# First attention: each unit's maximum written negated by one VectorE instruction, the scores' scale moved into the key masks

**Profiler page.** How to read it: one execution, slowest core, us unless ns; L and a number is a source line. 1 busy time by engine, 2 the same in 40 slices (tenths; PEclk the granted TensorE clock), 3 DMA queues, 4 the chain that set the end, 5 groups by cost and what they waited for, 6 DMA issues and landing times. The chain is left out here.

```text
span 1519.4 us, 22022 instructions
## 1 busy us (share of the span) xinstructions
PE 1268.2 (83%) x6723; PEld 974.5 (64%) x6724; DVE 805.7 (53%) x1606; ACT 605.4 (40%) x1150; POOL 547.8 (36%) x626
## 2 busy tenths in 40 slices
PE   5789897339999999976579999999999519999996
PEld 3235344326766666643358888888888418999996
DVE  4585645552222222216257777777776166666662
ACT  2433321001112121222256666666665205665562
POOL 2110100012222222130457777777766423433321
PEclk9998887559999999986679999999999668999998
DMA  5000000842221212100001111111110324533300
GB/s 159 4 1 28 28 1 28 298 155 59 60 64 59 66 58 66 50 8 0 28 21 32 52 53 53 53 49 50 52 46 32 134 92 129 177 129 103 110 16 6
DMA packets 71625, 99.04 MB, mean 65 GB/s; under 512 B 13788, under 2 KB 58460, under 8 KB 71168
## 3 DMA queue, kind: packets, MB, share of 16 engines
q1 hardware_dynamic: 59071, 65.71, 13.0%
q0 software_dynamic: 11648, 32.14, 7.2%
q10 hardware_dynamic: 832, 0.26, 0.1%
HBM read 67.74 MB, written 31.46 MB: 65 GB/s over the span
## 5 line engine op out<-in xcount | busy, mean ns | idle before, releaser
L1498 POOL TENSOR_TENSOR a1m_rstd<-a1m_var,a1m_power 128x18 f32<-128x18 f32 x39 | 126.7, 3247 | 88.6 <-DVE a1m_var L1801 88.6
L1600 PE MATMUL a_y_ps<-a_vwo,a1m_eT 128*128 128x256 f32 x640 | 144.6, 382 | 0.0
L1127 ACT ACTIVATE e_hT<-e_hT_ps 128x512 f32<-128x512 f32 x72 | 43.2, 600 | 248.9 <-PE e_hT_ps L1083 248.8
L1105 PE MATMUL e_y_ps<-e_w,e_hT 128*128 x576 | 133.3, 385 | 0.0
L1091 PE MATMUL e_h_ps<-e_w,e_xT 128*128 x288 | 132.2, 603 | 0.9 <-ACT e_xT L1121 0.9
L1600 PEld LDWEIGHTS a_y_ps<-a_vwo,a1m_eT 128*128 128x128 f32 x640 | 120.2, 192 | 15.1
L1105 PEld LDWEIGHTS e_y_ps<-e_w,e_hT 128*128 128x128 f32 x576 | 106.6, 190 | 15.0
L1157 DVE TENSOR_TENSOR e_y<-e_y_ps,e_b_b 128x256 f32<-128x256 f32 x72 | 30.6, 425 | 143.7 <-PE e_y_ps L1105 143.7
L2017 PE MATMUL e_y_ps<-e_w_hi,e_hT_hi 128*128 128x256 f32 x320 | 92.5, 289 | 12.8 <-DVE e_hT_lo L2148 12.8
L1151 DVE TENSOR_TENSOR e_h<-e_h_ps,e_b_b 128x512 f32<-128x512 f32 x72 | 49.8, 691 | 97.5 <-PE e_h_ps L1091 97.5
L1995 POOL DMA_INDIRECT out_dram<-e_y,e_target x40 | 42.9, 1073 | 161.9 <-DVE e_y L2167 161.9
(11 more groups left out here) (276 smaller groups left out, 3078.4 us busy)
## 6 DMA issues: line engine op xcount, KB each, us to landing
x_sb<-in_L_ffn_w_dram SPq DMA_DIRECT2D x16, 1024.0 KB
y_scratch<-e_y SPq DMA_DIRECT2D x72, 128.0 KB, 1.8
xn_scratch<-a0m_xn SPq DMA_DIRECT2D x4, 1024.0 KB, 4.5
e_w<-in_L_ffn_W_dram SPq DMA_DIRECT2D x2, 2048.0 KB, 10.5
e_w<-in_L_ffn_W_dram SPq DMA_DIRECT2D x4, 1024.0 KB, 15.4
xm_scratch<-a1m_xn SPq DMA_DIRECT2D x32, 128.0 KB, 1.7
xm_scratch<-x_sb SPq DMA_DIRECT2D x32, 128.0 KB
out_dram<-x_sb SPq DMA_DIRECT2D x32, 128.0 KB
```

Of the source, the lines that this page charges most:

```text
L1105: last = pe.matmul(y_ps[:, b, 0:D], hT[:, b, j * P:(j + 1) * P], w2[:, j, es[b], :], start=(j == 0), stop=(j == HC - 1))
L1498: pool.tensor_tensor(rstd[:, b, :], var[:, b, :], power[:], ALU.pow).then_inc(rstd_ready, 1)
L1600: last = pe.matmul(y_ps[:, t % 2, 0:D], eT[:, j, :], vwo[:, n, j, :], start=(j == 0), stop=(j == JT - 1))
```

**Starting point.**

| What | Value |
|---|---|
| Median of 3 runs | 1517.28 us (1516.09 to 1518.02) |
| The profiled execution, its own time | 1521.12 us |
| Its span in the profile | 1519.4 us |
| Mean granted TensorE clock of that execution | 0.906 |
| TensorE matmul busy | 1268.2 us, 83% |
| VectorE busy | 805.7 us, 53% |
| ScalarE busy | 605.4 us, 40% |
| GpSimd busy | 547.8 us, 36% |

**Reference program.**

```python
def _L0_xattn_ref(queries, keys, values, Wq, bq, Wk, bk, Wv, bv, Wo, bo):
    ...                                    # 16 heads of 16
    q = (queries @ Wq + bq).reshape(N, L, H, D)
    k = (keys @ Wk + bk).reshape(N, S, H, D)
    v = (values @ Wv + bv).reshape(N, S, H, D)
    sm = jnp.einsum('nlhd,nshd->nlhs', q, k) / math.sqrt(D)
    sm = jax.nn.softmax(sm, axis=1)        # over the 1024 queries
    attn = jnp.einsum('nlhs,nshd->nlhd', sm, v).reshape(N, L, H * D)
    return attn @ Wo + bo
...
x = x + _L0_xattn_ref(_layernorm(x, axis=-1), ctx_1024, ctx_1024, ...)
```

**Patch.** The maximum is reduced with the option that negates it, straight into the tile that is the exponential's bias; the instruction that multiplied it by minus the scale is gone, and with it the wait between the two. The scale of the scores (0.25) is now the value of the masks by which the keys are placed, and the exponential's own scale is gone.

```diff
-                pool.memset(odd_mask[:], 1.0).then_inc(pool_chain, 1)
+                pool.memset(odd_mask[:], SCALE).then_inc(pool_chain, 1)
...
-                chain.link(dve.tensor_scalar(parity[:, 0:1], parity[:, 1:2], -1.0, 1.0, ALU.mult, ALU.add))
+                chain.link(dve.tensor_scalar(parity[:, 0:1], parity[:, 1:2], -1.0, SCALE, ALU.mult, ALU.add))
...
-            mx, nmx = sb2("mx", [P, U]), sb2("nmx", [P, U])
+            nmx = sb2("nmx", [P, U])
...
                     act.activation(e_sb[:, spot(u), :], scores[:, u % 2, :], ACT.Exp, bias=nmx[:, u:u + 1],
-                                   scale=SCALE, accum_out=sums[:, u:u + 1]).then_inc(exp_done, 1)
+                                   accum_out=sums[:, u:u + 1]).then_inc(exp_done, 1)
...
                 def unit_max(n, u):
                     dve.wait_ge(scores_done, U * n + u + 1)
-                    chain.link(dve.tensor_reduce(mx[:, u:u + 1], scores[:, u % 2, :], AX.X, ALU.max))
-                    dve.tensor_scalar(nmx[:, u:u + 1], mx[:, u:u + 1], -SCALE, None, ALU.mult).then_inc(max_ready, 1)
+                    dve.tensor_reduce(nmx[:, u:u + 1], scores[:, u % 2, :], AX.X, ALU.max, negate=True).then_inc(max_ready, 1)
...
-                program(dve, row, chain, 2 * (TB + MOMENTS_STEPS) + 2 * U + 2 * KC)
+                program(dve, row, chain, 2 * (TB + MOMENTS_STEPS) + U + 2 * KC)
```

**Outcome.** Run time stayed within half a per cent, down by 0.44%.

The changed kernel takes 1509.93 us, the median of five runs (1508.92 to 1513.71), against 1517.28 us before (1515.75 to 1518.88). The ratio is 0.9956, with a 95% interval of 0.9940 to 0.9972: it is faster by about 7 us (7.35 by the medians, 6.7 by the ratio), and the interval does not reach 1.

A forecast was written before the change was run, and what follows sets the result against it. TensorE was taken to bound the first attention; twelve waits losing 2.4 to 4.8 us, perhaps half a microsecond from shorter ones, less some met by next waits, gave 3.3 us off: 1514.0 us, range 1509.5 to 1517.8.

The forecast's parts named there:

- What bounds the stage: First attention, 33 to 250 us: TensorE bounds it, its matmuls busy 186.82 of 217 us against 132.34 for VectorE.
- What each unit gives: Each of 40 units: exponential about 0.18 us earlier after its scores, VectorE free 0.15 to 0.2 us earlier.
- The strongest way to the other side: Negating maximum 0.5 us dearer than 1.23: waits lengthen about 0.3 us each, about 1521 us; slower by over 0.2%: 0.11.
- Where the gain lands: First attention: only where TensorE stands still behind a maximum, exponential or scaled value; 3.3 us off in all.
- twelve waits of TensorE: TensorE's waits of 11.4, 2.4 (scaled values) and 5.1 us (exponential): 0.2 to 0.4 us off each, 2.4 to 4.8 together.
- another half microsecond: A few shorter waits beyond the twelve may lose this much more; the next wait may meet some of the win.

**Why the prediction held in direction and was short in size.**

The range, 1509.5 to 1517.8 us, held the measured 1509.93 us at its very edge, by 0.4 us, and that is luck. The forecast gain was 3.3 us, the measured one 7.35 us.

- **What bounds the stage: held.** TensorE was said to bound the first attention, with VectorE free for much of it. From the first scores to the last exponential TensorE's matmuls take 176.4 of 205.6 us before and 175.0 of 200.7 us after.
- **What each unit gives: held.** The exponential was to start 0.18 us earlier after its maximum, and did (1.52 us before, 1.34 us after); VectorE was to be free 0.3 to 0.4 us earlier per pair, and VectorE's next instruction behind a pair of maxima, the addition of the output projection, starts at the pair that was read 2.28 us after the pair's start where it was 2.64 us. The strongest way to the other side, a dearer negating maximum, did not come: it lasts 1219 ns where the plain one lasted 1221 ns.
- **Where the gain lands: this step failed.** The sum let twelve waits of TensorE, for scaled values and exponentials, lose 0.2 to 0.4 us each, 2.4 to 4.8 us. Those waits lost 0.5 us, 18.9 to 18.4, and with the maximum negated but the scale left where it was they were 19.4 us. What lost more were waits that the sum left to "another half microsecond": TensorE waits for VectorE's addition of the output projection, 4.6 us before, 2.6 us after, and 6.0 us with a second multiplication in each unit. TensorE's waits fell by 3.7 us in all (30.6 to 26.9). That this is near the forecast 3.3 us is luck, as it came by other waits.
- **What the sum had no term for, and this failed too: the clock.** It took the matmuls' own time as fixed. In four traces with a multiplication of 128x1 behind each maximum the stage's matmuls take 176.4 to 179.2 us at a granted clock of 0.87 or 0.88; in three without it they take 172.8 to 175.0 us at 0.89 or 0.90. Between the two averages that is about 4 us; between the kernel before and the changed one themselves it is 1.4 us.

The main cause of the measured outcome is the instruction removed from VectorE. With the multiplication kept and only the scale moved, the kernel took 1518.54 us against 1518.67 us before (ratio 1.0014, 0.9986 to 1.0041); with the maximum negated and the scale left where it was, it took 1511.67 us (0.9962, 0.9941 to 0.9982).

Within that, the length of VectorE's queue seems to carry more than the latency ahead of the exponential. With an idle multiplication in the queue and the exponential as early as after the change, the ratio to before was 0.9986 (0.9965 to 1.0007); with the queue short and the exponential held back on ScalarE, it was 0.9965 (0.9939 to 0.9991). These two intervals overlap, so the order of the two parts is likely, not settled. That the queue counts is shown: the idle multiplication, for which nothing waits, makes the kernel 4.2 us slower (1.6 to 6.8) than the negation alone on the same chip. That the earlier exponential gives anything of its own is not.

The Trainium skill, page "VectorE: DVE Perf Modes", section "Rules for kernel authors", says of chained instructions on this engine to keep their number small rather than their semaphores. The traces here agree on the number: with an instruction on one element per partition, 0.15 us long, behind each of two maxima, the addition behind the pair started 0.36 us later if the exponential waited for its result (2.64 against 2.28 us) and 0.37 us later if nothing did (2.65 us). Each of them came with a wait, so no run here tells the instruction from its semaphore.

Whether the shorter queue raises the clock, and how, is open. The stage's clock was seen in seven single traces and not changed by itself. The mean clock of whole runs points the same way, weakly: on one chip 0.911 over ten runs of the negation alone against 0.908 over 30 of the kernel before, on another 0.912 over eight runs of the late exponential against 0.911 over 13, while runs of the kernel before alone spread from 0.902 to 0.918. Over 95 runs with a recorded clock, a least-squares line with one slope and one level for each kernel gives 0.90 us less for each thousandth more of mean granted clock (runs scatter by 1.35 us about it). By this line the change is worth an estimated 3.2 us at equal clock (standard error 0.7), the negation alone 3.3, the scale alone 0.1, the short queue with the late exponential 2.9 and the long queue with the early one 1.1; a second multiplication costs 2.9 (standard errors 0.5 to 0.6). By it, about 3 of the 7.35 us are there at equal clock and the rest goes with a higher clock. A line through runs shows what goes together and not what causes what, and the clocks of the five runs of the kernel before behind the 7.35 us are not on record, so part of the rest can be chance. For the late exponential this reading and the single trace differ: the line puts 2.9 us outside the clock, the trace shows only 1.1 us fewer waits. Which is right was not tried.

**What to carry to other kernels.**

When one engine bounds a stage and is nearly full, price a removed instruction by the whole queue that stands behind it on its own engine: the addition or scaling two places later may be what the busy engine waits for, and the waits that the removed instruction led to most directly may hardly shrink (18.9 to 18.4 us here). A small instruction that nobody waits for is still not free in a queue (1515.80 us with it, 1511.67 without). And a TensorE-bound stage may gain in the clock as well as in the waits, so a sum over waits alone can come out low; the traces here suggest it and do not settle it.

**What the runs showed of the hardware.**

The kernel before, unchanged, ran with mean granted clocks of 0.902 to 0.918 over whole executions, and its time went with them: 1522.75 us at 0.902, 1507.56 us at 0.918, a whole per cent, and faster at its best clock than the median of the changed kernel. The clock records of the seven traces hold two levels only, full and half (2.4 and 1.2 GHz), so a mean tells how long the lower level lasted. The Trainium skill, page "TensorE: Matmul & The Clock Gate", section "Part 1: The HAM clock gate", says that the lower level is the resting one, which activity lifts, and that where the first rise falls varies from run to run of one kernel. No run here shows the first rise by itself; what differs between the runs of one kernel here is the mean, 0.902 to 0.918. A comparison of two single traces of such a kernel says little until their clocks are laid beside them: here the two spans differ by 12.2 us at 0.906 and 0.913, and the medians by 7.35 us.
